# Recommender tower on one core: a rearranged front, a seventh field picked by matmuls, and the block diagonal built on VectorE

### What does this kernel compute?

```python
e = stack([tbl_f[ids[:, f]] for f in range(26)], axis=1)          # (2048, 26, 32)
x1 = einsum("bik,bjk,hij->bhk", e, e, W1) + b1[None, :, None]     # h = 128
x2 = einsum("bik,bjk,hij->bhk", x1, e, W2) + b2[None, :, None]
z = concatenate([x1, x2], axis=1).sum(axis=-1)                    # (2048, 256)
h = concatenate([z, dense_ctx], axis=1)
h = maximum(h @ W_top1 + b_top1, 0)                               # 512
h = maximum(h @ W_top2 + b_top2, 0)                               # 256
y = h @ W_top3                                                    # (2048, 1)
```

### What was edited?

- A seventh table (ten chunks of rows) is picked by matmuls, in rounds of four and three fields; 19 fields are gathered. The hot tables and the spread ids are laid out on 128 partitions where they had 125.
- Tile 0's ids come by a broadcast of their own, and its one-hots are made ahead of the weight addition. Its two picking rounds stand behind base matmuls 12 and 16, and the base uses six PSUM banks in place of eight. VectorE makes the first products of tile 0 before the base is evicted; the split of the dense weights (`dense_weights`) moves behind them, and their load behind the hot tables and the second half of `w2t`.
- In the front the order of products, transposes, folds and picks changes. The pair columns are laid out anew, and for n = 1 the pairs fill 128 rows where they had 97.
- `bd` is no longer zeroed and copied into by ScalarE (four copies a tile): VectorE multiplies `et` by each of two 0/1 columns and writes whole (`diagonals`).

```diff
-HOT = [20, 23, 24, 25, 2, 10]
+HOT = [17, 20, 23, 24, 25, 2, 10]
...
-HOT_CHUNKS_OF = [10, 10, 10, 10, 8, 8]
-ROUNDS = [range(0, 3), range(3, 6)]
+HOT_CHUNKS_OF = [10, 10, 10, 10, 10, 8, 8]
+ROUNDS = [range(0, 4), range(4, 7)]
...
+PICKS_AT = [12, 16]
...
-ROWS = [E_AT + HALF, E_AT]
-BASE = [0, ROWS[0]]
-PAIRS = ROWS[0] + ROWS[1] + 1
-LAST_ROW = [ROWS[0], ROWS[1] + 1]
+ROWS = [E_AT + HALF, P]
+
+BASE = [E_AT, 0]
+PAIRS = BASE[0] + ROWS[0]
...
+        side = sb("side", [P, SIDE])
...
-        ids_b = [sb(f"ids_b{p}", [HOT_P, HOTS, P + 2], f16) for p in range(2)]
+        ids_b = [sb(f"ids_b{p}", [P, HOTS, P + 2], f16) for p in range(2)]
...
-        hot_n = tt0_mem[0:HOT_P, WPACK_ALL:WPACK_ALL + HOT_F].rearrange("p (j c d) -> p j c d", j=HOTS, d=DIM)
+        hot_n = tt0_mem[:, WPACK_ALL:WPACK_ALL + HOT_F].rearrange("p (j c d) -> p j c d", j=HOTS, d=DIM)
...
-        wd = prod[0][:, :, :].rearrange("p r c -> p (r c)")[0:STACK_ROWS, 0:HID1]
+        wd = gathered[:, 2:5, :].rearrange("p b f -> p (b f)")[0:STACK_ROWS, WPACK_ALL:WPACK_ALL + HID1]
...
+        ids_0 = cw[:, :, :].rearrange("p s h -> p (s h)")[:, 2 * U0 * STRIPE:2 * U0 * STRIPE + HOTS * P].bitcast(i32)
...
-        base_bank = [ps_z[:, :], ps_1[:, :], ps_e[:, :], ps_s[:, :], ps_t_mem[0][:, 0:512],
-                     ps_t_mem[0][:, 512:], ps_t_mem[1][:, 0:512], ps_t_mem[1][:, 512:]]
+        base_bank = [ps_z[:, :], ps_1[:, :], *(m[:, i * 512:(i + 1) * 512] for m in ps_t_mem for i in range(2))]
...
+        def spread_ids(queue, t):
+
+            wait(queue, one_hot_ready, hot_count(t - 2))
+            queue.dma_start(ids_b[t % 2][:, :, 0:P], ids_d[t:t + 1, :].rearrange("a (j s) -> a j s", s=P)
+                            .partition_broadcast(P).rearrange("p a j s -> p (a j) s")
+                            ).then_inc(ids_ready[t % 2], 16)
...
+            sp.dma_start(ids_0, ap["hot_ids"][0:1, :].partition_broadcast(P).rearrange("p a j -> p (a j)")
+                         ).then_inc(s_ids_0, 16)
...
             w2_half = [slice(i * HALF, (i + 1) * HALF) for i in range(2)]
             sp.dma_start(w2t[:, w2_half[0], :], ap["w2t"][:, w2_half[0], :]).then_inc(s_w2[0], 16)
-            sp.dma_start(wd, ap["wd"]).then_inc(s_wd, 16)
             sp.dma_start(hot_n, ap["hot"]).then_inc(s_hot, 16)
             sp.dma_start(w2t[:, w2_half[1], :], ap["w2t"][:, w2_half[1], :]).then_inc(s_w2[1], 16)
+            sp.dma_start(wd, ap["wd"]).then_inc(s_wd, 16)
             sp.dma_start(wz1[:, :, :], ap["za"]).then_inc(s_wz, 16)
...
                 p, k = t % 2, t // 2
-                sp.wait_ge(t_copied[0], GROUPS * (t + 1))
+                for n in range(2):
+                    sp.wait_ge(t_copied[n], GROUPS * (t + 1))
...
-            spread_ids(0)
-            spread_ids(1)
-            spread_ids(2)
+            spread_ids(sp, 2)
...
                     pool.wait_ge(s_base_ps, FIELDS)
+                    pool.wait_ge(s_wparts, 5)
...
+            for q in range(QUADS):
+                rows, own = slice(q * DIM, (q + 1) * DIM), q % SIDE
+                nc.vector.memset(side[rows, own:own + 1], 1.0)
+                last = nc.vector.memset(side[rows, 1 - own:2 - own], 0.0)
+            last.then_inc(s_side, 1)
...
+            dve.wait_ge(s_ids_0, 16)
+            nc.vector.tensor_copy(ids_b[0][:, :, 0:P], ids_0.rearrange("p (j s) -> p j s", s=P)).then_inc(ids_ready[0], 16)
+            dve.wait_ge(s_row_no, 1)
+            one_hots(0)
...
             nc.vector.tensor_tensor(wpack_all, wpack_all, wpack_t, ALU.add).then_inc(s_packed, 1)
 
-
...
+            def diagonals(t):
+                p = t % 2
+
+                wait(dve, t_done[1], GROUPS * (t - 1))
+                dve.wait_ge(et_done, 2 * t + 2)
+                dve.wait_ge(s_side, 1)
+                for i in range(SIDE):
+
+                    last = nc.vector.tensor_scalar(bd[p][:, :, i, :], et[p][:, :, :], side[:, i:i + 1], None, ALU.mult)
+                last.then_inc(bd_ready, 1)
+
             def mirrored_by(t, h, n):
 
-                return t * 4 + (n * 2 + h if t == 0 else h * 2 + n) + 1
+                return 4 * t + 2 * h + n + 1
...
-                    nc.vector.tensor_copy(prod[h][:, :, E_AT:E_AT + HALF], e[:, :, 0:HALF])
+                    nc.vector.tensor_copy(prod[h][:, :, BASE[0] + E_AT:PAIRS], e[:, :, 0:HALF])
...
-            one_hots(0)
+            dve.wait_ge(s_dn_ps, len(DENSE_TURNS))
+            for h in range(2):
+                for n in range(2):
+                    at, none = BASE[n] + ONE_AT, BASE[n] + NONE_AT
+                    nc.vector.memset(prod[h][:, :, none:none + E_AT - NONE_AT], 0.0)
+                    last = nc.vector.memset(prod[h][:, :, at:at + 1], 1.0)
+            last.then_inc(s_prodc, 1)
+
+            dve.wait_ge(s_hot, 16)
+            hot_rows = hot_n[0:HOT_P]
+            for i in range(PARTS):
+                nc.vector.tensor_copy(hot_table[:, :, :, i, :], hot_rows).then_inc(s_hot_parts, 1)
+                dve.wait_ge(s_hot_parts, 2 * i + 1)
+                if i < PARTS - 1:
+                    nc.vector.tensor_tensor(hot_rows, hot_rows, hot_table[:, :, :, i, :], ALU.subtract
+                                            ).then_inc(s_hot_parts, 1)
+                    dve.wait_ge(s_hot_parts, 2 * i + 2)
             transposed(0, 0)
             dve.wait_ge(s_prodc, 1)
             dve.wait_ge(s_ones, 1)
+
+            dve.wait_ge(s_dn_ev, len(DENSE_TURNS))
+            products(0, 0, 0)
+            place_rows(0, 0)
+            dense_weights()
+            dve.wait_ge(s_wz, 32)
+            nc.vector.tensor_tensor(wz1[:, :, :], wz1[:, :, :], wz1_t, ALU.add).then_inc(s_wz_added, 1)
+
+            place_rows(0, 1)
+            transposed(0, 1)
+            diagonals(0)
+            products(0, 0, 1)
+            for n in range(2):
+                products(0, 1, n)
+            one_hots(1)
+
+            dve.wait_ge(s_own0, 1)
             dve.wait_ge(s_base_ev, FIELDS)
-            place_rows(0, 0)
-            products(0, 0, 0)
-            place_rows(0, 1)
-            products(0, 1, 0)
-            transposed(0, 1)
-            for h in range(2):
-                products(0, h, 1)
-            one_hots(1)
-
-            dve.wait_ge(s_own0, 1)
-            fold(0)
+            fold_within(0)
             place_rows(1, 0)
+            fold_across(0)
             dve.wait_ge(s_fold, 1)
-            fold(1)
+            fold_within(1)
+            fold_across(1)
+            place_rows(1, 1)
             transposed(1, 0)
-            place_rows(1, 1)
+            products(1, 0, 0)
             transposed(1, 1)
-            for n in range(2):
-                products(1, 0, n)
+            diagonals(1)
+            products(1, 0, 1)
             dve.wait_ge(s_fold, 2)
             fold_kept(0)
             dve.wait_ge(s_fold, 3)
             fold_kept(1)
 
-            for s in range(1, TILES):
+            for n in range(2):
+                products(1, 1, n)
+            one_hots(2)
+            transposed(2, 0)
+            products(2, 0, 0)
+            for n in range(2):
+                place_rows(2, n)
+            transposed(2, 1)
+            diagonals(2)
+            products(2, 0, 1)
+            one_hots(3)
+
+            for s in range(2, TILES):
                 for n in range(2):
                     products(s, 1, n)
-                if s == 1:
...
                 if s + 1 < TILES:
                     for n in range(2):
                         place_rows(s + 1, n)
                         transposed(s + 1, n)
+                    diagonals(s + 1)
...
+            act.wait_ge(s_ids_16, 1)
+            act.dma_start(ids_d, ids_h[:, :]).then_inc(s_ids_d, 16)
...
+            act.wait_ge(s_ids_d, 16)
+            spread_ids(act, 1)
...
-                bank, (common, spec) = base_bank[x % 8], bank_columns(n, g)
+                bank, (common, spec) = base_bank[x % len(base_bank)], bank_columns(n, g)
...
-            act.wait_ge(s_base_ps, FIELDS)
-            zero(1).then_inc(s_zero, 1)
...
-            def diagonal(t, q):
-                p = t % 2
-                rows = slice(q * DIM, (q + 1) * DIM)
-                if q == 0:
-
-                    wait(act, t_done[1], GROUPS * (t - 1))
-                    act.wait_ge(et_done, 2 * t + 2)
-                    act.wait_ge(s_zero, min(t + 1, 2))
-                last = copy(bd[p][rows, :, q % SIDE, :], et[p][rows, :, :])
-                if q == QUADS - 1:
-                    last.then_inc(bd_ready, 1)
...
-                parts = [(0, E_AT, 0, (S_0, S_1)[n], (C_ONE, 0)[n], HALF + 1),
-                         (0, BLOCK, E_AT, (S_1, S_0 + 1)[n], c, HALF),
-                         (X_AT, BLOCK, own, S_OWN, c + U0 - OWN_FIRST, OWN_SLOTS),
+                parts = [(X_AT, BLOCK, own, S_OWN, c + U0 - OWN_FIRST, OWN_SLOTS),
                          (X_AT, BLOCK, own + BLOCK, S_OWN, c + U0 - OWN_FIRST + OWN_SLOTS, OWN_SLOTS)]
                 if n == 0:
```

(140 more changed lines are left out.)

24 lines of the change are left out of this document (removed).

### What did one profiled run look like?

The page is one execution under the profiler, slowest core; times in us unless marked ns, Lnnn a source line. Parts: engine busy times, 40 slices in busy tenths (PEclk is TensorE's granted clock), DMA queues, the critical chain, the costliest instruction groups (busy, mean ns, idle before and its releaser), DMA issues.

```text
span 488.0 us, 25012 instructions
## 1 busy us (share of the span) xinstructions
PE 431.1 (88%) x10849; PEld 388.1 (80%) x10849; DVE 323.2 (66%) x1453; ACT 357.9 (73%) x889; POOL 321.5 (66%) x327
## 2 busy tenths in 40 slices
PE   2863555787999999999999999999999999999998
PEld 2542545687989898998989898998998989998986
DVE  5289999568776858494849495957786675865000
ACT  4553876755778879695969787887978787979743
POOL 5787787777777777777777777777777777400000
PEclk9989686897999999999999999999999999999999
DMA  8622100332112121212121121212121211100000
GB/s 287 155 63 31 16 9 14 91 67 37 17 21 35 21 37 18 38 17 38 20 35 20 23 33 22 35 21 34 23 33 22 36 20 21 17 8 6 8 8 3
DMA packets 29776, 17.82 MB, mean 37 GB/s; under 512 B 20277, under 2 KB 28645, under 8 KB 29666
## 3 DMA queue, kind: packets, MB, share of 16 engines
q0 software_dynamic: 10240, 5.26, 8.5%
q1 hardware_dynamic: 18994, 9.77, 8.0%
q10 hardware_dynamic: 432, 1.18, 0.8%
HBM read 14.77 MB, written 0.03 MB: 30 GB/s over the span
## 4 chain that ended last, share of the span: by engine, by line
PE 53%; ACT 26%; issue 7%; DVE 0%
PE ps_t L829 20%; ACT tt L630 15%; PE ps_z L856 13%; PE ps_s L842 8%; ACT bd L630 8%; PE ps L881 3%; PE ps L882 3%; PE ps L891 2%; ACT late L719 1%; PE ps L879 1%; ACT y L630 1%; PE ps_z L923 1%; PE ps L898 1%; PE ps_z L866 0%; ACT cw L630 0%
## 5 line engine op out<-in xcount | busy, mean ns | idle before, releaser
L378 POOL DMA_INDIRECT gathered<-in_tbl,idx_all x320 | 320.7, 1002 | 99.8 <-issue 97.2
L630 ACT ACTIVATE tt<-ps_t 32x96 f32<-32x96 f32 (+4 forms) x588 | 231.9, 394 | 80.7 <-PE ps_t L829 62.8
L829 PE MATMUL ps_t<-bd,prod 64*64 64x54 f32 (+2 forms) x8192 | 161.0, 221 | 32.5 <-issue 16.5
L829 PEld LDWEIGHTS ps_t<-bd,prod 64*64 64x64 f32 (+2 forms) x8192 | 141.3, 126 | 53.1 <-issue 35.6
L856 PE MATMUL ps_z<-tt,cw 128*128 128x128 f32 x928 | 121.8, 281 | 1.1 <-ACT late L703 1.1
L856 PEld LDWEIGHTS ps_z<-tt,cw 128*128 128x128 f32 x928 | 109.5, 192 | 4.1 <-issue 1.5
L561 DVE TENSOR_TENSOR prod<-et,ps_e 128x16 f32<-128x16 f32 (+3 forms) x832 | 94.6, 191 | 0.0
L567 DVE TENSOR_TENSOR prod<-et,ps_e 128x256 f32<-128x256 f32 (+2 forms) x192 | 81.7, 480 | 1.1
L520 DVE TENSOR_REDUCE gathered<-ps_s 128x96 f32<-128x288 f32 x32 | 14.5, 454 | 89.0 <-PE ps_s L842 85.4
L630 ACT ACTIVATE bd<-et 32x864 f32<-32x864 f32 x64 | 60.2, 941 | 11.5 <-DVE et L532 10.1
L511 DVE TENSOR_SCALAR one_hot<-ids_b,row_no 125x768 bf16<-125x768 f16 x160 | 54.0, 409 | 0.0
(11 more groups left out here) (123 smaller groups left out, 238.1 us busy)
## 6 DMA issues: line engine op xcount, KB each, us to landing
gathered<-in_tbl,idx_all POOLq DMA_INDIRECT x320
ids_b<-hot_ids SPq DMA_DIRECT2D x16, 187.5 KB
late<-tt SPq DMA_DIRECT2D x144, 6.5 KB
w2t<-in_w2t SPq DMA_DIRECT2D x2, 832.0 KB, 17.4
late<-in_wt ACTq DMA_DIRECT2D x2, 512.0 KB
tt<-in_hot SPq DMA_DIRECT2D x1, 937.5 KB
gathered<-in_wa SPq DMA_DIRECT2D x1, 840.0 KB, 6.5
tt<-in_wb SPq DMA_DIRECT2D x1, 840.0 KB, 8.3
```

Of the source, the lines that this page charges most:

```text
L378: pool.indirect_dma_start(out=gathered[:, b, f * DIM:(f + 1) * DIM], out_offset=None, in_=tables[f], in_offset=bass.IndirectOffsetOnAxis(a ...
L630: return nc.scalar.activation(dst, src, ACT.Copy)
L829: last = nc.tensor.matmul(ps_t[n][first:end, u * SIDE:(u + 1) * SIDE, j * COLS:(j + 1) * COLS], prod[h][rows, r - h * HR, BASE[n] + first: ...
```

### What were the times without the change?

| what | value |
|---|---|
| median of 3 runs | 491.34 us (490.89 to 494.81) |
| profiled execution | 489.81 us, span 488.0 us |
| TensorE matmul busy over the span | 431.1 us (88%) |
| VectorE, ScalarE, GpSimd busy | 323.2, 357.9, 321.5 us |
| TensorE busy from 300 to 400 us | 98.62 us of 100 |
| TensorE busy from 40 to 60 us, granted clock | 7.88 us of 20, 0.74 |
| VectorE busy from 40 to 80 us | 38.15 us of 40 |
| ScalarE `bd` copies (line 630) from 225 to 400 us | 28, 26.3 us, mean 941 ns |
| VectorE idle before `place_rows` (line 520) from 225 to 400 us | 43.8 us |
| DMA, second and third of 40 slices; fourth and fifth | 155 and 63 GB/s; 31 and 16 GB/s |

### What was predicted before the run?

The prediction took TensorE to bound the loop and VectorE the front. Tile 2 starting about 8 us sooner (-8) and seventh-field picking (+5.6) gave about 489 us, range 481 to 497, with 0.57 for within 1%.

### What happened to the run time?

Run time went up by 1.6%.

The changed kernel takes 499.63 us (median of 4 runs, 498.25 to 503.98) where the kernel before took 492.04 us beside it: a ratio of 1.0161 with a 95% interval of 1.0084 to 1.0238. It is slower, by 0.8 to 2.4%. Its profiled execution has a span of 497.1 us against 488.0 us, 9.1 us more.

A forecast was written before the change was run, and what follows sets the result against it.

The forecast's parts named there:

- VectorE ... idles about 6 us a tile before placing rows: In the loop, VectorE's idle time of about 6 us a tile was to absorb two wide multiplications and a larger one-hot.
- A larger one-hot: In the loop, VectorE's one-hot for seven fields was to fit in its idle time of about 6 us a tile.
- ScalarE has room there: In the loop, where TensorE is busy 98.62 of 100 us, taking four block-diagonal copies off ScalarE shortens nothing by itself.
- [T]en [picking matmuls] cost 0.43 us: In the loop, the seventh field adds ten TensorE matmuls a tile, 0.43 us; over 13 turns 5.6 us are lost.
- The wider pair blocks: In the loop, n = 1 pair blocks cost nothing: triples with 33 and 45 columns in their second load both take 1.07 us.
- Tile 2 to start about 8 us sooner: In the front, filled waits, an earlier load and a shorter pause bring tile 2 forward about 8 us.
- not 3 us: In the front, the hot-table load, over 128 partitions and ahead of the dense weights, may land some 3 us sooner.
- the 2 us forecast: In the front, three block diagonals move onto VectorE at about 2 us each, judged by other one-pass operations.
- The sum: Whole kernel: 8 us gained by tile 2's earlier start, 5.6 us lost to picking, so about 489 us.
- The forecast for the slow side: Hot tables no sooner, diagonals lengthen VectorE's front chain, tile 2 again at 113 us, picking a pure loss: 497 us.

### Why was the prediction wrong?

**The main cause.** The change makes VectorE's chain in each turn of the loop 4.0 us longer: 1.3 us for the block diagonal and 2.6 us because ten one-hot instructions take 5.94 us in place of 3.34 us. The chain (from the second placing of picked rows to the last product of the next tile's first half) had 3.6 us to spare as a mean of 12 turns. It now ends last: in all 12 turns TensorE's triples start 0.1 us behind it. With the slow instruction alone made quick again the kernel took 485.1 us, with the block diagonal alone put back on ScalarE 480.8 us, with both 482.9 us, against 499.6 us: either relief brings the chain back under its limit, and both together give no more. Which of the three is best these times do not settle.

In numbers, the turn went from 25.54 to 26.62 us, 13 us over 12 turns, while the front gained only 2.7 us. The wait for the chain is 0.53 us of the 1.08 us that a turn lost (4.0 us longer, 3.6 us to spare and 0.1 us from the chain's end to the triples make 0.5 us), the ten picking matmuls of the seventh field are 0.42 us, and 0.14 us are pauses without a named releaser. The reliefs gave back 0.86 to 1.28 us a turn, more than the wait, because such pauses grew shorter too (in two of the three kernels the triples behind the first picking round fell from 1.99 us to 1.35 and 1.39 us). Why they did is open. So is 0.35 us a turn in another run: with 3.1 us a turn added to VectorE's chain in the kernel before, within the room, it took 498.6 us against 494.0 us, though the chain still ended ahead of the triples.

**Why the one-hot became slow.** The ids of one tile lie in rows of 128 with a gap of two elements, and the one-hot matrix had no gap, so the instruction reads rows and can write one run (the trace prints both sides alike, as 125x896, and does not show which). Six rows against a run of 768 took 406 ns; seven against a run of 896 took 668 ns; seven rows against seven rows, the matrix stored with the same gaps, 471 ns for the same 896 columns. Three rows against a run of 384 took 0.32 us a piece in sequence, as against 0.33 us for twice the columns in six rows. So in these shapes what counts is how the two sides' rows go together, not the number of columns. As an estimate from times in sequence, the quick pieces (0.334 us for 768 columns, 0.168 us for one row of 128) take 0.26 ns a column beyond a fixed part, the slow ones (0.595 us for 896, 0.321 us for 384) 0.54 ns, twice as much. The Trainium skill, "VectorE: DVE Perf Modes", section "Mode 2×_2P — use both read ports for one tensor", says that both read ports can serve one source only if the outermost non-unit dimension is even, or odd and equal for source and destination. All these timings agree with it, if the matrix without gaps counts as one run.

**The steps**, as the prediction put them, the one that decided first:

- "VectorE ... idles about 6 us a tile before placing rows", and so takes "two wide multiplications and a larger one-hot instead" at no cost. This is the step that decided. The idle time lies ahead of the placing, where VectorE waits for TensorE; it can't be used by work that may start only behind the second placing and must be done before the next tile's triples. The room was the 3.6 us behind the chain, and the change took 4.0 us. In the kernel before with 6.7 us added there the kernel took 527.0 us, 6.8% more; were the 6.3 us of idle time the room, only 0.4 us a turn would have been left over.
- "A larger one-hot" had no price of its own. By its columns it would have been 3.34 us x 896/768, or 3.9 us. It took 5.94 us, and 3.96 us with the matrix stored in rows with the gaps of the ids, so that price would have held but for the row count.
- "ScalarE has room there, so taking its four block-diagonal copies away shortens nothing by itself". In the kernel before ScalarE's last copy ended 0.05 to 0.06 us ahead of the triples in each of 12 turns, so ScalarE did set their start. But the wait was short: the stretch that ends there took 0.92 us, and 0.76 to 0.78 us in the three kernels with VectorE relieved, whose ScalarE also had fewer triples to copy out.
- "[T]en [picking matmuls] cost 0.43 us, and 13 loop turns pick: 5.6 us are lost." The price held, by a misread row: the 1.21 us belong to 26 matmuls, not 28, which gives 0.47 us. The shortest rounds differ by 0.42 us. As a net loss it did not show where VectorE was relieved: the turn was then 25.34 to 25.76 us, against 25.54 us before.
- "The wider pair blocks ... should cost nothing": this held. The triples behind the first picking round took 1.99 us before and after, and 1.07 and 1.08 us in their shortest turns. The new layout also spares ScalarE 60 copies of triples (588 before, 528 after), which the prediction left out.
- "Tile 2 to start about 8 us sooner": 3.9 us sooner, 109.18 against 113.04 us, and the loop's first mark (the first matmul of the top layer) 2.7 us sooner. The mechanism at the start was right and stronger than thought, as the split of the hot tables began 9.5 us sooner, not 3 us, and tile 0's triples 9.0 us sooner. What ate it was the same chain: dense weights and block diagonals moved into it (1.3 to 1.5 us a tile, less than the 2 us forecast), and the one-hots of tiles 1, 2 and 3 took 2.5 us more each. With the quick one-hot the loop's first mark came 7.4 us sooner than in the kernel before, close to the 8 us, and with the block diagonal on ScalarE as much, but with both only 4.5 us, in one profile each. So most of what these kernels win over the kernel before is won in the front.
- The sum, 8 us gained and 5.6 us lost, had the picking as the only loss in the loop, where 13 us were lost. The forecast for the slow side, 497 us, was near the measured time by luck: its path (late tables, tile 2 at 113 us again, the picking as a pure loss) did not happen.

### What carries over to other kernels?

Room is not the idle time of an engine but the distance between the end of one chain and the moment when the other engine is ready for it: take both times from several turns of the timeline (here the distance varied from 2.9 to 4.1 us), and compare everything that a change adds to that chain with the difference. Near the limit two additions share one threshold, so undoing either may recover all, and no single one is "the" cost. When an operation's shape changes, do not scale its time by the number of elements: read whether the new shape still goes through at the old rate, and give source and destination the same rows.

### What did the runs show of the hardware that was not expected?

- A VectorE comparison of 16-bit ids went from 406 ns (6 rows of 128) to 668 ns (7 rows of 128) against an output in one run, and 471 ns with the output in rows too.
- The hot tables of 125 partitions (937.5 KB) were ready at 26.33 us; 1120 KB on 128 partitions were ready by 16.86 us. From 16 to 20 us DMA moved 148 GB/s before and 321 GB/s after, as two rows of the windows view show (stretch, length, busy times of the engines, clock, DMA share, GB/s), before and after:

```profile
16.00:20.00 4.00, 4.00 (x9) 2.34 (x8) 2.59 (x5) 2.17 (x12) 3.09 (x4) 1.00 0.56 148
```

```profile
16.00:20.00 4.00, 3.40 (x6) 2.04 (x7) 3.97 (x11) 1.18 (x6) 3.69 (x2) 1.00 1.07 321
```

  The Trainium skill, "DMA: Bandwidth & Descriptors", section "Why a DMA increments its semaphore by 16 and not by 1", says that a transfer is spread over the largest number of engines up to 16 that divides the slowest dimension of both its sides: an estimate from that page is 5 engines for 125 rows and 16 for 128. The shares of 0.56 and 1.07 point that way, as do those of longer stretches (0.40 and 110 GB/s from 18 to 26 us before, 1.02 and 416 GB/s from 10 to 16 us after); no run here changed the partitions alone, as the order of the loads changed with them.
- A block diagonal cost VectorE two multiplications with a 0/1 column, 0.68 us each for 864 columns of f32, 1.3 us a tile, where ScalarE took four copies of 941 ns.
